# Edge sums and maxima by node: parts of 20, 60 and 20 batches, gathers of 128 rows, mended rows as a block

## The chip, the cores and the metric

One core of a Trainium2 chip runs the kernel. A core has TensorE (PE, matmul), VectorE (DVE), ScalarE (ACT), GpSimd (POOL) and SyncE (SP); all issue DMAs here. The metric is the device time of one execution in microseconds, median of several. Before the change it is 1207.63 us (three runs, 1206.93 to 1208.21).

## The reference

A graph has 3125 nodes and 103,125 edges; an edge has a source node and 32 attributes. For each node the edges that have it as source are summed, their maximum is taken, and their mean. A two-layer network works on the 97 numbers, and its result is added to the node's own 64 features and normalised.

```python
row = edge_index[0]
seg_sum = jax.ops.segment_sum(edge_attr, row, num_segments=N)
seg_max = jax.ops.segment_max(edge_attr, row, num_segments=N)
cnt = jax.ops.segment_sum(ones, row, num_segments=N)
seg_mean = seg_sum / jnp.maximum(cnt, 1.0)
seg_max = jnp.where(cnt > 0, seg_max, 0.0)
h = jnp.concatenate([seg_sum, seg_max, seg_mean, u[batch]], axis=1)
h = jax.nn.relu(h @ W1 + b1)
x = _layernorm(x + h @ W2 + b2)
```

The edges are not in the order of `src`, so the kernel sorts them by it.

## The kernel before, in words

**Batches and parts.** A tile is 128 edges, a batch is 8 tiles, a group 10 batches. There are 100 batches and a rest of 6 tiles (the last of 85 edges). `PARTS` divides the groups into three parts, each sorted and reduced for itself: 2, 5 and 3 groups, so 20, 50 and 30 batches. Part s has M[s] tiles and its own tensors in HBM: `sorted_s` (edges in order of node), `scanned_s` (running sum and maximum of each edge, 64 floats, 256 B a row).

**Stages.** "count" makes a histogram of a part's keys by one-hot matrices (VectorE) and matmuls, whose running sum says where each node starts and ends; ScalarE writes this table to HBM and reads it back by node ("load"), 125 partitions of 25 nodes. "place" works out, batch by batch, the place of every edge in its part (TensorE, ScalarE and VectorE; VectorE's last step is `place`). POOL then scatters the batch's rows to `sorted`, one indirect DMA for each tile of 128 rows (`scatter_tile`). VectorE may be at most ten batches ahead, the size of the ring `place`; `scattered` counts retired batches. "heads" marks on the part's 128 x M[s] grid where a node begins, and computes from each node's end the row that holds its result (`at_n`). "scan" reads the sorted edges in chunks of up to 134 columns (`xs`, two buffers), runs 32 sum scans and 32 maximum scans over each, and ScalarE writes the result (`rs`, two buffers) to `scanned`. A chunk after the first carries on from the one before it ("chained").

**Mending.** A node's edges may go over from one partition to the next. "carry" computes for each partition what came over from those before it. "mend" gathers one row of each partition, the one in which that node ends (POOL, 128 rows, `mend_rows`), VectorE adds the carry, and "put" scatters the 128 rows back to where they came from (POOL, `put_rows`). Only then may the part's results be gathered.

**Gathers and end.** `fetch_nodes` gathers the results by node, one indirect DMA of 125 rows for each j in 0 to 24, part after part: 75 in all. "join" adds parts 0 and 1. The nodes of part 2 arrive in eight blocks of 4, 4, 4, 3, 3, 3, 2 and 2 columns; each goes through transposes, two matmul layers and the normalisation while the next is gathered. Matmuls whose result nobody reads (`keep_warm`) stand between. SyncE writes the first six blocks as one transfer of 656 KB, the last two as one of 125 KB.

**The order of the work.** `PLAN` is the program order of VectorE, TensorE and ScalarE; `POOL_PLAN` that of POOL. They are written by hand, and each engine runs its own in order, waiting on semaphores. SyncE's order is a loop over parts: the edge rows of a part's groups (and of the next group), then the part's chunks. Each engine's queue is in order, so whatever stands behind a waiting instruction waits too.

Of the kernel before, what the change touches and what calls it, by code (L numbers as in the profile page):

```python
# [22 lines left out]
F32 = mybir.dt.float32  # L23
# [3 lines left out]
U32 = mybir.dt.uint32  # L27
# [26 lines left out]
PARTS = [2, 5, 3]  # L54
# [15 lines left out]
for _m in M:  # L70
# [21 lines left out]
        ("load", 1), ("place", 20, 25), ("mend", 0), ("place", 25, 30), ("count", 2), ("place", 30, 33), ("heads", 1),  # L92
        ("place", 33, 35), ("place", 35, 40),
        ("scan", 1, 0), ("place", 40, 42), ("scan", 1, 1), ("place", 42, 45),
        ("scan", 1, 2), ("carry", 1), ("place", 45, 46), ("load", 2), ("place", 46, 47), ("mend", 1),
        ("place", 47, 50), ("rest",), ("heads", 2), ("residual",), ("scan", 2, 0), ("scan", 2, 1), ("carry", 2),
# [4 lines left out]
POOL_PLAN = [("scatter", 0, 2), ("scatter", 2, 4), ("mend", 0), ("scatter", 4, 5), ("put", 0),  # L101
             ("scatter", 5, 7), ("scatter", 7, 9), ("mend", 1), ("scatter", 9, 10),
             ("rest",), ("put", 1), ("fetch", 0, 0, 1), ("landed",), ("fetch", 0, 1, NODE_J), ("fetch", 1, 0, EARLY_J),
             ("mend", 2), ("fetch", 1, EARLY_J, NODE_J - 2), ("put", 2), ("fetch", 1, NODE_J - 2, NODE_J),
             ("fetch", 2, 0, NODE_J)]
# [9 lines left out]
def gnn_kernel(nc, x, src, edges, u, w1, b1, w2, b2, out):  # L115
    sorted_d = [nc.dram_tensor(f"sorted_{s}", [P * M[s], FE], F32, kind="Internal").ap() for s in range(NP_)]
    scanned_d = [nc.dram_tensor(f"scanned_{s}", [P * M[s] + 1, FR], F32, kind="Internal").ap() for s in range(NP_)]
# [6 lines left out]
    with ExitStack() as ctx:  # L124
# [52 lines left out]
        end_n = sb("end_n", [NODE_P, NP_, NODE_J])  # L177
        cnt_n = sb("cnt_n", [NODE_P, NP_, NODE_J])
        has_n = sb("has_n", [NODE_P, NP_, NODE_J])
        at_f = sb("at_f", [NODE_P, NODE_J])  # L180
        beg_n = sb("beg_n", [NODE_P, NODE_J])
        hp_n = sb("hp_n", [NODE_P, NODE_J])
        hc_n = sb("hc_n", [NODE_P, NODE_J])
        at_n = sb("at_n", [NODE_P, NP_, NODE_J], U32)
# [22 lines left out]
        got = sb("got", [NODE_P, NP_ - 1, NODE_J, FR])  # L207
        feat = sb("feat", [NODE_P, NODE_J, 3 * FE])
# [130 lines left out]
        def _(sp):  # L339
# [72 lines left out]
            sp.wait_ge(out_done, 32)  # L412
# [3 lines left out]
        def _(pool):  # L416
# [45 lines left out]
            def mend_rows(s):  # L462
# [3 lines left out]
                for par in range(2):  # L466
# [4 lines left out]
                    out=mended[:, s, :], out_offset=None, in_=scanned_d[s],  # L471
# [18 lines left out]
            for step in POOL_PLAN:  # L490
# [14 lines left out]
                elif step[0] == "landed":  # L505
                    retire(N_GROUPS, 0, RT)
                elif step[0] == "mend":
                    mend_rows(step[1])
                elif step[0] == "put":
                    put_rows(step[1])  # L510
                elif step[0] == "fetch":
                    fetch_nodes(*step[1:])
# [3 lines left out]
        def _(act):  # L516
# [58 lines left out]
            for step in PLAN:  # L575
# [7 lines left out]
                elif step[0] == "load":  # L583
                    s = step[1]
                    act.wait_ge(table_out, 32 * (s + 1))
                    act.dma_start(end_n[:, s, :], by_partition(ends_d[s][0:N_NODES])).then_inc(table_in, 16)
                    act.dma_start(cnt_n[:, s, :], by_partition(counts_d[s][0:N_NODES])).then_inc(table_in, 16)
# [18 lines left out]
                elif step[0] == "scan":  # L606
# [5 lines left out]
                                  rs[:, k % 2, 0:b - a, :].rearrange("p a b -> p (a b)")).then_inc(rs_out[k % 2], 16)  # L612
                elif step[0] == "carry" and step[1] == 0:
# [35 lines left out]
        def _(pe):  # L649
# [138 lines left out]
            for k in range(NB + 2):  # L788
# [19 lines left out]
                if k < NB:  # L808
# [12 lines left out]
        def _(dve):  # L821
# [84 lines left out]
            def late_constants():  # L906
# [4 lines left out]
                v.memset(cnt_all[:, :], 0.0)  # L911
                v.memset(blank[:, 0:FE], 0.0)
# [15 lines left out]
            for step in PLAN:  # L928
# [74 lines left out]
                elif step[0] == "heads":  # L1003
# [5 lines left out]
                    st.inc(v.tensor_tensor(cnt_all[:, :], cnt_all[:, :], cnt_n[:, s, :], ALU.add))  # L1009
                    st.wait(dve)  # L1010

                    st.inc(v.tensor_scalar(hp_n[:, :], beg_n[:, :], 1.0 / M[s], 0.5 / M[s] - 0.5, ALU.mult, ALU.add))

                    st.inc(v.tensor_tensor(at_f[:, :], at_f[:, :], has_n[:, s, :], ALU.mult))
                    st.wait(dve)
                    st.inc(v.tensor_scalar(hp_n[:, :], hp_n[:, :], ROUND, ROUND, ALU.add, ALU.subtract))
                    v.tensor_scalar(at_n[:, s, :], at_f[:, :], float(P * M[s]), None, ALU.add)
                    st.wait(dve)
# [7 lines left out]
                    for j in range(NODE_J):  # L1026
                        if j % RING_J == 0 and rings >= 1:
                            dve.wait_ge(heads_used, rings)
                        v.tensor_scalar(head_p[:, j % RING_J, :], ramp[0:NODE_P, 0:P], hp_n[:, j:j + 1], None, ALU.is_equal)
                        ins = v.tensor_scalar(head_c[:, j % RING_J, 0:M[s]], ramp[0:NODE_P, 0:M[s]], hc_n[:, j:j + 1], None,  # L1030
# [177 lines left out]
```

## Time and profile before

| | |
|---|---|
| median of 3 runs | 1207.63 us |
| the profiled execution | 1209.06 us, its span 1207.0 |
| POOL busy | 899.8 us (75%), 916 instructions |
| DVE busy | 756.5 us (63%) |
| PE, ACT busy | 584.1 us (48%), 390.3 us (32%) |
| mean granted TensorE clock | 0.555 |
| DMA | 71.49 MB, mean 59 GB/s |

The span is the time from the first to the last instruction; the device's own time is a little longer. Busy time counts only execution, so an engine that is busy for three quarters can still be the one that everything waits for, when the rest is the gap between its own instructions. In the rows below, L439 is line 439 of the kernel before; "issue" means that the engine waited for nothing that the profile shows. A row in order of time gives start, duration, engine, line, operation, written tile<-read tiles, and in brackets the idle time before it with what ended it.

### The profile page before, as it was taken

Reading aid. Unit: us, or ns where it says so; the run is one execution under the profiler, and the core shown is the slowest. Engines: PE = TensorE matmul, PEld = TensorE weight load, DVE = VectorE, ACT = ScalarE, POOL = GpSimd, SP = SyncE. Lnnn points to the kernel's source line nnn. Section 1 sums busy time; section 2 is a strip of 40 time slices with the busy share of each in tenths; the row PEclk is TensorE's granted clock in tenths of the full one; section 3 lists DMA queues with packets and bytes.
Section 4 is the critical chain, followed back from the end, with each engine's and each line's share of the span. In section 5 each row is a group of like instructions: output and inputs, shape, how many; then the busy total and the mean of one; then the engine's idle time right before and its main releaser. Section 6 shows DMA issues by size and latency. Waiting matters only on the chain.

```text
span 1207.0 us, 20217 instructions
## 1 busy us (share of the span) xinstructions
PE 584.1 (48%) x5866; PEld 504.5 (42%) x5869; DVE 756.5 (63%) x1935; ACT 390.3 (32%) x1891; POOL 899.8 (75%) x916
## 2 busy tenths in 40 slices
PE   6877466744457644444665754051614072000065
PEld 5766356634457634443653754041614071000023
DVE  8788599778877534337976743489793177019513
ACT  6666300623346533330151643041514060000012
POOL 4677777777777777777777777777777777777773
PEclk9986555555555555555565555555655555555576
DMA  2001101031230101101011010453231010044411
GB/s 87 13 13 34 34 13 35 15 122 50 85 123 13 35 14 34 35 13 36 14 35 35 13 35 13 180 231 124 92 153 40 14 39 13 13 150 166 147 22 36
DMA packets 37505, 71.49 MB, mean 59 GB/s; under 512 B 18523, under 2 KB 31881, under 8 KB 35670
## 3 DMA queue, kind: packets, MB, share of 16 engines
q1 hardware_dynamic: 5446, 28.50, 7.1%
q0 software_dynamic: 29584, 15.94, 5.7%
q10 hardware_dynamic: 2432, 26.57, 5.5%
q8 instruction: 16, 0.26, 0.1%
q14 instruction: 27, 0.22, 0.1%
HBM read 30.27 MB, written 40.59 MB: 59 GB/s over the span
## 4 chain that ended last, share of the span: by engine, by line
POOL 65%; issue 26%; DVE 5%; PE 2%; DMA 1%; POOLq 1%; ACT 0%; DVEq 0%
POOL sorted L439 61%; POOL got L485 3%; DVE rs L1078 2%; DVE rs L1080 2%; DVE hot_c L827 1%; PE misc_p L657 1%; DMA sorted<-rows,place 1%; PE match L806 0%; POOL mended L470 0%; DMA got<-scanned,at_n 0%; PE entry_p L796 0%; POOL scanned L476 0%; PE steps_p L796 0%; POOLq L454 0%; POOLq L451 0%
## 5 line engine op out<-in xcount | busy, mean ns | idle before, releaser
L439 POOL DMA_INDIRECT sorted<-rows,place x806 | 789.1, 979 | 257.1 <-issue 244.5
L538 ACT ACTIVATE rank_of<-match 128x128 bf16<-128x128 f32 x806 | 209.6, 291 | 390.5 <-PE match L686 242.3
L685 PE MATMUL match<-hot_t 128*128 128x128 bf16 x806 | 170.6, 300 | 112.2 <-ACT hot_t L527 112.1
L693 PE MATMUL entry_p<-part,hot_t 95*128 95x33 bf16 x806 | 112.9, 242 | 208.3 <-DVE part L865 208.3
L693 PEld LDWEIGHTS entry_p<-part,hot_t 95*128 95x128 bf16 x806 | 97.9, 124 | 217.9 <-DVE part L865 217.6
L538 ACT ACTIVATION_READ_ACCUMULATOR rank_of<-match 128x1 f32 x806 | 180.2, 224 | 0.0
L686 PE MATMUL match<-before,ident_b 128*128 128x128 bf16 x806 | 173.0, 303 | 0.0
L685 PEld LDWEIGHTS match<-hot_t 128*128 128x128 bf16 x806 | 111.5, 141 | 135.7 <-issue 129.0
L527 ACT COPY hot_t<-hot_tp 128x1024 bf16<-128x1024 bf16 (+1 forms) x101 | 102.0, 1010 | 44.6 <-PE hot_tp L674 43.9
L877 DVE TENSOR_TENSOR place<-base,rank 128x8 f32 (+2 forms) x101 | 17.1, 169 | 156.3 <-POOLq L446 129.1
L686 PEld LDWEIGHTS match<-before,ident_b 128*128 128x128 bf16 x806 | 114.4, 142 | 0.6 <-issue 0.3
L694 PE MATMUL entry_p<-part,hot_t 95*128 95x33 bf16 x806 | 113.0, 242 | 0.0
L657 PE MATMUL misc_p<-hot_c 128*95 128x33 bf16 x798 | 82.6, 248 | 51.0 <-DVE hot_c L831 47.9
L674 PE MATMUL hot_tp<-ident_b,hot 128*128 128x128 bf16 x806 | 101.8, 305 | 0.0
L694 PEld LDWEIGHTS entry_p<-part,hot_t 95*128 95x128 bf16 x806 | 100.2, 128 | 0.0
L657 PEld LDWEIGHTS misc_p<-hot_c 128*95 128x95 bf16 x798 | 71.4, 189 | 62.5 <-DVE hot_c L831 37.5
L522 ACT COPY steps<-steps_p 95x264 f32<-95x264 f32 (+1 forms) x101 | 38.0, 376 | 179.8 <-PE steps_p L668 179.7
L827 DVE TENSOR_TENSOR hot_c<-const_p,hi_b 128x760 bf16<-128x760 f32 x100 | 93.3, 938 | 3.7 <-PE misc_p L657 2.2
L827 DVE TENSOR_TENSOR hot<-const_p,hi_b 128x760 bf16<-128x760 f32 (+1 forms) x101 | 94.9, 939 | 0.0
L674 PEld LDWEIGHTS hot_tp<-ident_b,hot 128*128 128x128 bf16 x806 | 83.7, 147 | 0.0
L668 PE MATMUL steps_p<-hot 128*95 128x33 bf16 x806 | 82.6, 269 | 1.0
L859 DVE TENSOR_TENSOR_SCAN runs<-const_p,steps 95x297 f32<-95x297 f32 x101 | 78.0, 772 | 3.5
(165 smaller groups left out, 878.5 us busy)
## 6 DMA issues: line engine op xcount, KB each, us to landing
sorted<-rows,place POOLq DMA_INDIRECT x806
scanned<-rs ACTq DMA_DIRECT2D x3, 4288.0 KB
rows<-in_edge_attr SPq DMA_DIRECT2D x20, 640.0 KB
xs<-sorted SPq DMA_DIRECT2D x3, 2144.0 KB, 9.3
scanned<-rs ACTq DMA_DIRECT2D x2, 2560.0 KB
scanned<-rs ACTq DMA_DIRECT2D x1, 4224.0 KB
scanned<-rs ACTq DMA_DIRECT2D x1, 3584.0 KB
xs<-sorted SPq DMA_DIRECT2D x2, 1280.0 KB, 9.3
```

Of the source, the lines that this page charges most:

```text
L439: pool.indirect_dma_start(out=sorted_d[s], out_offset=bass.IndirectOffsetOnAxis(ap=place[0:n, slot, t:t + 1], axis=0), in_=rows[0:n, slot, ...
L527: nc.scalar.copy(hot_t[:, par, 0:nt, :].rearrange("p a b -> p (a b)"), hot_tp[:, 0:nt * P]).then_inc(hot_t_ready, 1)
L538: ins = nc.scalar.activation(rank_of[:, par, t, :], match[h][:, (t % (BT // 2)) * P:(t % (BT // 2) + 1) * P], ACT.Relu, accum_out=rank[:, ...
L657: ins = nc.tensor.matmul(misc_p[0:HI, 0:LO], one_hot[:, par, t, 0:HI], one_hot[:, par, t, HI:P], start=first and t == 0, stop=final and t ...
L668: ins = nc.tensor.matmul(by_tile[:, :, t], hot[:, par, t, 0:HI], hot[:, par, t, HI:P], start=True, stop=True)
L674: ins = nc.tensor.transpose(hot_tp[:, t * P:(t + 1) * P], hot[:, par, t, :], ident_b[:, :])
L685: nc.tensor.matmul(o, hot_t[:, par, t, :], hot_t[:, par, t, :], start=True, stop=False)
L686: ins = nc.tensor.matmul(o, ident_b[:, :], before[:, :], start=False, stop=True)
L693: nc.tensor.matmul(o, hot_t[0:HI, par, t, :], part1[0:HI, par, :, t], start=True, stop=False)
L694: ins = nc.tensor.matmul(o, hot_t[0:HI, par, t, :], part2[0:HI, par, :, t], start=False, stop=True)
L827: ins = v.tensor_tensor(dst[:, 0:nt, 0:HI], ramp_p.unsqueeze(1).to_broadcast([P, nt, HI]), hi_b[:, bass.ds(c, nt)].unsqueeze(2).to_broadca ...
L859: v.tensor_tensor_scan(flat(runs), keep_p[0:HI, :], flat(steps), 0.0, ALU.mult, ALU.add).then_inc(dve_step, 1)
```

## The change

The parts become 2, 6 and 2 groups: 20, 60 and 20 batches. `PLAN` is reordered to fit: part 1's four chunks of 120 columns are scanned between pairs 45 and 48 (a pair is two batches), part 2's two have 134 and 32 columns, and "mend 1" stands behind "residual". In `POOL_PLAN` "mend 1" stands behind the rest, and the three "put" steps are gone.

A mended row is no longer scattered back. `scanned_s` gets 128 rows more at its end, and ScalarE writes the 128 mended rows there as one plain copy. "heads" therefore computes, with eight more small vector instructions or so, whether a node begins in an earlier partition than it ends in; if so `at_n` points to the block at the end. The tables by node, `got` and `feat` have 128 partitions instead of 125; the last three hold count zero and point to the blank row, so that each node gather has 128 rows. The result is written by block, eight transfers, the last two of 64 KB each.

```diff
-PARTS = [2, 5, 3]
+PARTS = [2, 6, 2]
-             ("mend", 2), ("fetch", 1, EARLY_J, NODE_J - 2), ("put", 2), ("fetch", 1, NODE_J - 2, NODE_J),
+             ("mend", 2), ("fetch", 1, EARLY_J, NODE_J), ("fetch", 2, 0, NODE_J)]
...
-    scanned_d = [nc.dram_tensor(f"scanned_{s}", [P * M[s] + 1, FR], F32, kind="Internal").ap() for s in range(NP_)]
+    scanned_d = [nc.dram_tensor(f"scanned_{s}", [P * M[s] + 1 + P, FR], F32, kind="Internal").ap() for s in range(NP_)]
...
-        end_n = sb("end_n", [NODE_P, NP_, NODE_J])
+        end_n = sb("end_n", [P, NP_, NODE_J])
...
-        got = sb("got", [NODE_P, NP_ - 1, NODE_J, FR])
-        feat = sb("feat", [NODE_P, NODE_J, 3 * FE])
+        got = sb("got", [P, NP_ - 1, NODE_J, FR])
+        feat = sb("feat", [P, NODE_J, 3 * FE])
...
-            cuts = [0, NB - 2, NB]
-            for k in range(2):
-                a, b = blocks[cuts[k]][0], blocks[cuts[k + 1] - 1][1]
-                sp.wait_ge(o_ready, cuts[k + 1])
+            for k, (a, b) in enumerate(blocks):
+                sp.wait_ge(o_ready, k + 1)
                 sp.dma_start(out.rearrange("(p j) f -> p j f", p=NODE_P)[:, a:b, :], o_s[:, a:b, :]).then_inc(out_done, 16)
...
-            def put_rows(s):
-                pool.wait_ge(mend_done, s + 1)
-                pool.indirect_dma_start(
-                    out=scanned_d[s], out_offset=bass.IndirectOffsetOnAxis(ap=mend_at[:, s:s + 1], axis=0),
-                    in_=mended[:, s, :], in_offset=None).then_inc(mend_out, 16)
...
+                elif step[0] == "mend":
+                    s = step[1]
+                    act.wait_ge(mend_done, s + 1)
+                    act.dma_start(scanned_d[s][P * M[s] + 1:P * M[s] + 1 + P, :], mended[:, s, :]).then_inc(mend_out, 16)
...
+                v.memset(end_n[:, :, :], 0.0)
+                v.memset(cnt_n[:, :, :], 0.0)
...
+                    st.inc(v.tensor_tensor(over_n[:, :], tail_n[:, :], hp_n[:, :], ALU.is_gt))
+                    st.inc(v.scalar_tensor_tensor(far_n[:, :], tail_n[:, :], 1.0, at_f[:, :], ALU.add, ALU.subtract))
+                    st.wait(dve)
+                    st.inc(v.tensor_tensor(far_n[:, :], far_n[:, :], over_n[:, :], ALU.mult))
+                    st.wait(dve)
+                    st.inc(v.tensor_tensor(at_f[:, :], at_f[:, :], far_n[:, :], ALU.add))
```

**POOL, behind the last full batch.** Before: (the first row is the rest's six scatters; `mended` the gather for mending, `scanned<-mended` the put, `feat` and `got` the node gathers)

```order
L439 DMA sorted<-rows,place 31488x32 x6
L476 DMA scanned<-mended,mend_at 51201x64
L485 DMA feat<-scanned,at_n 125x64 x25
L485 DMA got<-scanned,at_n 125x64 x20
L470 DMA mended<-scanned,mend_at 128x64
L485 DMA got<-scanned,at_n 125x64 x3
L476 DMA scanned<-mended,mend_at 31489x64
L485 DMA got<-scanned,at_n 125x64 x27
```

After:

```order
L438 DMA sorted<-rows,place 21248x32 x6
L469 DMA mended<-scanned,mend_at 128x64
L478 DMA feat<-scanned,at_n 128x64 x25
L478 DMA got<-scanned,at_n 128x64 x20
L469 DMA mended<-scanned,mend_at 128x64
L478 DMA got<-scanned,at_n 128x64 x30
```

The puts are gone, the mend of part 1 has come behind the rest, and the node gathers have 128 rows.

**SyncE, from part 1's chunks to part 2's.** Before: (`xs<-sorted` is a chunk, `rows` edge rows for the batches)

```order
L381 DMA xs<-sorted 128x4288 x2
L381 DMA xs<-sorted 128x4224
L391 UNCONDITIONAL_BRANCH
L391 ISA
L357 ISA
L357 DMA rows<-in_edge_attr 128x1280
L357 ISA
L357 DMA rows<-in_edge_attr 128x1280
L391 REGISTER_ALU
L391 COMPARE_AND_BRANCH
L396 DMA rows<-in_edge_attr 128x160
L398 DMA rows<-in_edge_attr 85x32
```

After:

```order
L382 DMA xs<-sorted 128x3840 x4
L392 UNCONDITIONAL_BRANCH
L358 DMA rows<-in_edge_attr 128x1280 x2
L392 REGISTER_ALU
L392 COMPARE_AND_BRANCH
L397 DMA rows<-in_edge_attr 128x160
L399 DMA rows<-in_edge_attr 85x32
```

Three chunks stood ahead of the rows for groups 8 and 9 (two rounds of a loop); now four stand ahead of those for group 9 alone.

**SyncE, the end.** Before:

```order
L398 DMA rows<-in_edge_attr 85x32
L381 DMA xs<-sorted 128x4288
L381 DMA xs<-sorted 128x3584
L411 DMA out_nodes<-rs 125x1344
L411 DMA out_nodes<-rs 125x256
```

After:

```order
L382 DMA xs<-sorted 128x4288
L382 DMA xs<-sorted 128x1024
L410 DMA out_nodes<-rs 125x256 x3
L410 DMA out_nodes<-rs 125x192 x3
L410 DMA out_nodes<-rs 125x128 x2
```

The second chunk of part 2 has 1024 elements (32 columns of 32) in a partition instead of 3584, and the result leaves in eight transfers.

## Rows read from the trace of the kernel before

**Rows 1.** The page, part 4: the chain that ended last, shares by engine.

```profile
POOL 65%; issue 26%; DVE 5%; PE 2%; DMA 1%; POOLq 1%; ACT 0%; DVEq 0%
```

**Rows 2.** Waits of POOL: engine, line, waited for: us in total, times, longest.

```profile
POOL sorted L439 <- DVE place L877: 12.0, 2, 11.7
```

**Rows 3.** Groups: busy us, mean ns of one | idle us before, by releaser.

```profile
L439 POOL DMA_INDIRECT sorted<-rows,place x806 | 789.1, 979 | 257.1 <-issue 244.5 <-DVE place L877 12.0 <-DMA sorted<-rows,place 0.6
...
L827 DVE TENSOR_TENSOR hot_c<-const_p,hi_b 128x760 bf16<-128x760 f32 x100 | 93.3, 938 | 3.7 <-PE misc_p L657 2.2 <-issue 0.8 <-DVE lo_b L889 0.3
...
L485 POOL DMA_INDIRECT got<-scanned,at_n x50 | 60.5, 1211 | 15.2 <-issue 15.2
...
L485 POOL DMA_INDIRECT feat<-scanned,at_n x25 | 30.1, 1203 | 7.6 <-issue 7.3 <-DMA sorted<-rows,place 0.3
...
L476 POOL DMA_INDIRECT scanned<-mended,mend_at x3 | 3.0, 994 | 0.9 <-issue 0.9
L470 POOL DMA_INDIRECT mended<-scanned,mend_at x3 | 3.0, 988 | 0.9 <-issue 0.9
```

**Rows 4.** POOL in order of time (start us, us, instruction): first gather.

```profile
1073.50 1.23 POOL L485 DMA_INDIRECT feat<-scanned,at_n  x1 [0.31 <-DMA sorted<-rows,place]
```

**Rows 5.** VectorE: places of batches 20, 95 and 96.

```profile
215.39 0.17 DVE L877 TENSOR_TENSOR place<-base,rank 128x8 f32 x1 [0.33 <-DVE base L872]
...
972.49 0.17 DVE L877 TENSOR_TENSOR place<-base,rank 128x8 f32 x1 [0.35 <-DVE base L872]
...
978.01 0.17 DVE L877 TENSOR_TENSOR place<-base,rank 128x8 f32 x1 [0.33 <-DVE base L872]
```

**Rows 6.** POOL: first scatters of batches 20 and 96.

```profile
240.95 0.97 POOL L439 DMA_INDIRECT sorted<-rows,place  x1 [0.30 <-issue]
...
1022.87 0.96 POOL L439 DMA_INDIRECT sorted<-rows,place  x1 [0.30 <-issue]
```

**Rows 7.** VectorE: scans of parts 1 and 2, the last carry.

```profile
770.07 0.44 DVE L1078 TENSOR_TENSOR_SCAN rs<-misc_p,xs 128x134 f32<-128x134 f32 x1 [9.75 <-DMA xs<-sorted]
...
1081.63 0.44 DVE L1078 TENSOR_TENSOR_SCAN rs<-misc_p,xs 128x134 f32<-128x134 f32 x1 [56.16 <-issue]
...
1103.36 0.45 DVE L1078 TENSOR_TENSOR_SCAN rs<-misc_p,rs,xs 128x112 f32<-128x112 f32 x1
...
1124.91 0.43 DVE L1080 TENSOR_TENSOR_SCAN rs<-cap_p,rs,xs 128x112 f32<-128x112 f32 x1
...
1130.71 0.22 DVE L1108 COPY carry<-misc_p 128x64 f32<-128x64 f32 x1 [0.46 <-PE misc_p L772]
```

**Rows 8.** DMA issues: tiles, queue, count, KB each, median us to landing.

```profile
xs<-sorted SPq DMA_DIRECT2D x1, 2112.0 KB, 19.5
...
out_nodes<-rs SPq DMA_DIRECT2D x1, 656.2 KB
...
scanned<-mended,mend_at POOLq DMA_INDIRECT x3, 2.2
```

**Rows 9.** VectorE in order of time: join of part 1, the third mend.

```profile
1142.64 0.82 DVE L1143 TENSOR_TENSOR feat<-feat,got 125x640 f32<-125x640 f32 x1 [11.71 <-DMA got<-scanned,at_n]
...
1145.20 0.18 DVE L1114 TENSOR_TENSOR mended<-mended,carry 128x32 f32<-128x32 f32 x1
```

**Rows 10.** Order of time: last gather, its use, last vector instruction.

```profile
1188.10 1.20 POOL L485 DMA_INDIRECT got<-scanned,at_n  x1 [0.30 <-issue]
...
1190.98 0.23 DVE L1158 TENSOR_TENSOR feat<-feat,got 125x64 f32<-125x64 f32 x1 [0.67 <-DMA got<-scanned,at_n]
...
1198.70 0.29 DVE L1184 TENSOR_TENSOR rs<-rs,rstd 125x128 f32<-125x128 f32 x1
```

**Rows 11.** Waits of SyncE.

```profile
SPq L124 <- DMA out_nodes<-rs: 7.3, 1, 7.3
```

**Rows 12.** Stretches: length, busy of five engines, PEclk, DMA share, GB/s.

```profile
1171.00:1178.00 7.00, 6.05 (x21) 4.29 (x22) 2.29 (x9) 1.57 (x3) 5.55 (x5) 0.54 0.12 21
1178.00:1185.00 7.00, 5.07 (x28) 3.06 (x26) 1.99 (x9) 3.08 (x8) 5.48 (x5) 0.97 0.11 21
```

More of the change, by code:

```diff
@@ L91 @@
         ("scan", 0, 0), ("place", 15, 17), ("scan", 0, 1), ("carry", 0), ("place", 17, 20),
[L92 to L96, printed above, removed]
+        ("load", 1), ("place", 20, 25), ("mend", 0), ("place", 25, 33), ("count", 2), ("place", 33, 36), ("heads", 1),
+        ("place", 36, 40), ("place", 40, 45),
+        ("scan", 1, 0), ("place", 45, 46), ("scan", 1, 1), ("place", 46, 47), ("scan", 1, 2), ("place", 47, 48),
+        ("scan", 1, 3), ("carry", 1), ("load", 2),
+        ("place", 48, 50), ("rest",), ("heads", 2), ("residual",), ("mend", 1), ("scan", 2, 0), ("scan", 2, 1), ("carry", 2),
         ("join", 1, 0), ("mend", 2), ("join", 1, 1)]
 EARLY_J = 20
-POOL_PLAN = [("scatter", 0, 2), ("scatter", 2, 4), ("mend", 0), ("scatter", 4, 5), ("put", 0),
-             ("scatter", 5, 7), ("scatter", 7, 9), ("mend", 1), ("scatter", 9, 10),
-             ("rest",), ("put", 1), ("fetch", 0, 0, 1), ("landed",), ("fetch", 0, 1, NODE_J), ("fetch", 1, 0, EARLY_J),
-             ("mend", 2), ("fetch", 1, EARLY_J, NODE_J - 2), ("put", 2), ("fetch", 1, NODE_J - 2, NODE_J),
-             ("fetch", 2, 0, NODE_J)]
+POOL_PLAN = [("scatter", 0, 2), ("scatter", 2, 4), ("mend", 0), ("scatter", 4, 6), ("scatter", 6, 8), ("scatter", 8, 10),
+             ("rest",), ("mend", 1), ("fetch", 0, 0, 1), ("landed",), ("fetch", 0, 1, NODE_J), ("fetch", 1, 0, EARLY_J),
+             ("mend", 2), ("fetch", 1, EARLY_J, NODE_J), ("fetch", 2, 0, NODE_J)]
 BLOCKS = [4, 4, 4, 3, 3, 3, 2, 2]
@@ L175, in gnn_kernel @@
         rows = sb("rows", [P, GB, BT, FE])
-        end_n = sb("end_n", [NODE_P, NP_, NODE_J])
[L178 to L184, printed above, removed]
+        end_n = sb("end_n", [P, NP_, NODE_J])
+        cnt_n = sb("cnt_n", [P, NP_, NODE_J])
+        has_n = sb("has_n", [P, NP_, NODE_J])
+        at_f = sb("at_f", [P, NODE_J])
+        beg_n = sb("beg_n", [P, NODE_J])
+        hp_n = sb("hp_n", [P, NODE_J])
+        hc_n = sb("hc_n", [P, NODE_J])
+        tail_n = sb("tail_n", [P, NODE_J])
+        over_n = sb("over_n", [P, NODE_J])
+        far_n = sb("far_n", [P, NODE_J])
+        at_n = sb("at_n", [P, NP_, NODE_J], U32)
         blank = sb("blank", [1, FR])
@@ L470, in mend_rows @@
                 pool.indirect_dma_start(
-                    out=mended[:, s, :], out_offset=None, in_=scanned_d[s],
+                    out=mended[:, s, :], out_offset=None, in_=scanned_d[s][0:P * M[s], :],
                     in_offset=bass.IndirectOffsetOnAxis(ap=mend_at[:, s:s + 1], axis=0)).then_inc(mend_in, 16)
-            def put_rows(s):
-                pool.wait_ge(mend_done, s + 1)
-                pool.indirect_dma_start(
-                    out=scanned_d[s], out_offset=bass.IndirectOffsetOnAxis(ap=mend_at[:, s:s + 1], axis=0),
-                    in_=mended[:, s, :], in_offset=None).then_inc(mend_out, 16)
             def fetch_nodes(s, j0, j1):
```

39 lines of the change are left out of this document (21 added, 18 removed).

## The prediction

> **What bounds the kernel now.** I read the chain of waits first: GpSimd (POOL) is 65% of it and "issue", mostly the 0.3 us between two of its instructions, another 26% [rows 1]. Then POOL's own waits: beside those 0.3 us it waits once for a result, 11.7 us for the first batch's places; afterwards it never stands still for another engine [rows 2]. So the time is the count of POOL's DMA issues, times their pitch, plus what follows the last. The costliest groups give the pitches [rows 3], busy plus idle over the count: a scatter of 128 rows (789.1 + 257.1 - 11.7) / 806 = 1.284 us; a gather of 125 rows (60.5 + 15.2) / 50 = 1.514 and (30.1 + 7.6) / 25 = 1.508; the gather of mended rows, 128 rows of the same 256 B, (3.0 + 0.9) / 3 = 1.30; the scatter of mended rows 1.30. POOL's order of time shows the node gathers starting at 1073.50 [rows 4] and the last at 1188.10; vector work ends at 1198.99 [rows 10]; then SyncE waits 7.3 us for the result's transfers [rows 11]. Span 1207.0; the profiled execution took 1209.06, 1.4 above the median of 1207.63.
>
> **The change, part by part.**
>
> 1. Block of mended rows. POOL loses three indirect scatters: 3 x 1.30 = 3.9 us. "mend 1" only moves from among the scatters to behind them: no change in the count. The rows now go out by ScalarE's queue as plain copies.
>
> 2. Gathers of 128 rows, 75 of them. The nearest row is the mended gather, same source, same row size, 128 rows: 1.30 against 1.512 [rows 3], so 0.21 x 75 = 15.9 us saved. The bounds: 0.228 each by the scatter's 1.284, 17.1 us; or nothing, if the 0.2 us came from something other than the row count. I take 15.9. The three blank rows more per gather are in the nearest row's price.
>
> 3. VectorE before the gathers. "count 1" handles 60 batches instead of 50; 10 more, each two instructions of which the larger takes 0.94 us [rows 3], so 9 to 19 us; I take 12, as the other has a third of its columns, and 1 for two memsets and the eight small vector instructions added to "heads". Batch 20 was placed at 215.39 and POOL took it at 240.95 [rows 5, 6]: a margin of 25 us becomes 13. Covered.
>
> Part 1 now ends at batch 79, not 69, and has four scan chunks of 120 columns, not three of 134, 134 and 132. The first scan of part 1 started at 770.07 [rows 7]; ten batches are 80 x 1.284 = 102.7 us of POOL, less 1.3 for a scatter gone: it starts at about 871.5. A chunk of 134 costs 21.7 us unchained (1081.63 to 1103.36), one of 112 chained 22.0 (to 1125.34), so 120 columns about 20 and three times 23. A pair of batches is 11.1 (2 x 5.53, [rows 5]), the carry 5.6 (1125.34 to 1130.93). Batch 96 is placed after four chunks, three pairs, the carry and itself: 871.5 + 20 + 69 + 33 + 5.6 + 5.5 = 1004.6. POOL reaches it at 1022.87 - 2.6 = 1020.3 [rows 6], the 2.6 for two issues gone or moved behind. The margin of 45 us (978.18 to 1022.87) falls to about 16, not below zero. SyncE loads the last group's rows only after it has issued the fourth chunk, which waits for the second scan's end, near 926; a chunk that ran beside a write took 19.5 us [rows 8], the rows come by 950, and POOL needs them near 958. Covered, by 8 us, the thinnest cover. If it is gone, each late microsecond is one of the total.
>
> 4. The tail of part 2. First gather at 1073.50 - 2.6 = 1070.9; 45 gathers at 1.30 to the third mend at 1129.4; five more; part 2's gathers could start at 1137.2. They need the mended block written. Its carry is early: the last scan has 32 columns, not 112, so between 6 and 22 us instead of 22.0; with the start 2.6 earlier it is ready by 1118, 11 us ahead of POOL. Then: the 20th gather of part 1 starts at 1128.1 and lands 2.9 later [rows 10], join and mend on VectorE take 2.7 (1142.64 to 1145.38, [rows 9]), and the write lands about 2.2 after issue, as the indirect one does [rows 8]: 1136.2. POOL, woken, needs under 1 us. Stall between 0 and 2; I take 0.5.
>
> 5. After the last gather, which then starts at about 1137.7 + 24 x 1.30 = 1168.9. Before, 2.9 us until it landed and 8.0 until vector work ended (1190.98 to 1198.99, [rows 10]). The gathers now come 14% closer, so TensorE has less time per block. In 1171 to 1178, granted 0.54 of the clock (mostly the 1.2 GHz level), it was busy 6.05 of 7 us; in 1178 to 1185, granted 0.97 (2.4 GHz), 5.07 of 7 with a third more instructions [rows 12]. At the high level it keeps up; at the low one 86% of the time was filled already, so with 14% less of it nothing is left for its waits on the other engines, and the blocks slip. From nothing to 7 us; I take 2, between the two stretches.
>
> 6. Result by blocks. Today 656 KB and then 125 KB leave within 1.2 us, and SyncE waits 7.3 [rows 8, 11]. Afterwards only the last block of two nodes, 64 KB, is left to write at the end, behind the two before it. A write of 32 KB lands 2.2 after issue [rows 8]; I take 2.6, so 4.7 saved. Ends: 5.1 saved, or none if the blocks queue up.
>
> The Trainium skill speaks against this edit: DMA: Bandwidth & Descriptors, Rules for kernel authors, says many small transfers should be made into one large one, as under 64 KB one pays mostly overhead. By its fit (Anatomy of one DMA: about 2.0 us plus bytes at 436 GB/s) the large transfer would cost 3.5 us and the last small one 2.15, an estimate that gives 1.4 us instead of 4.7. The trace's 7.3 us disagrees with that fit, and decides.
>
> Sum: -3.9 - 15.9 + 0.5 + 2.0 - 4.7 = -22.0 us. From 1209.06 profiled, 1187.1; from the median 1207.63, 1185.6.
>
> **The rivals.**
>
> TensorE becomes the bound of the tail: the clock stays at 1.2 GHz through part 2's blocks and the slip is 5 to 7 us, not 2. For it: the kernel's mean clock is 0.555, and the stretch at the low level was already nearly full. Against: the next one had the high level [rows 12]. Gives 1189 to 1191.
>
> The result's blocks queue one behind the other (the mechanism behind the skill's rule on small transfers): the end stays at 7.3 us after the last vector instruction. For: all go by one queue from 125 partitions. Against: they are 5 us apart early on. Gives 1190.
>
> A 128-row gather costs what the 125-row one does, so that the change doesn't do what it says: only 3.9 and 4.7 remain, and no denser tail, 1207.6 - 8.6 = 1199. For: the gather differs from the mended one in destination. Against: rows 3, where two different 128-row forms agree within 0.02.
>
> Slower than before: POOL starves at batch 96 because VectorE's stages stand in a row. If the loads of chunks two to four were exposed, each at 19.5 us [rows 8], 58 us come on top of 1004.6: 42 late, 1185.6 + 42 = 1228. It decides against the change once VectorE loses 16 + 22 = 38 us between batches 80 and 96. Against: the two x buffers let a load start a scan and a pair ahead, 34 us, and only the first scan of part 1 waited for its load before (9.75 us, [rows 7]).
>
> A milder form, some 5 to 12 us lost there or at the last group's rows: 1191 to 1198.
>
> **How the numbers follow.** Forecast case 1181 to 1188.5: 0.63. TensorE bound 0.12. Queued result 0.05. Mild starving 0.07. No gain of the gathers 0.04. Slower 0.03. Better than 1181 (no slip, no stall, a still cheaper end, 1.284 per gather) 0.06. Time 1185.6, range 1180 to 1193: it takes in the clock and the queued result and leaves out about 0.15. A difference of 0.2%, 2.4 us, is what can be told from none. Faster 0.96; the same 0.01; slower 0.03.
>
> **What would show it.** Groups: 75 gathers at about 990 ns, not 1205; no indirect scatter of mended rows. POOL's waits: no idle over 0.4 us between batch 0 and the gathers of part 2, where one of up to 2 us may stand before the first. VectorE's place of batch 96 near 1005 and POOL's near 1020. SyncE's last wait 2 to 3 us. From the last gather's landing to the last vector instruction 8 to 12 us, with TensorE's rows in it at one or the other level. It is wrong if POOL shows a wait for a place or for rows, if gathers stay at 1.2 us, or if the end holds 7 us.

## The result, and the profile after

| | before | changed |
|---|---|---|
| median, us | 1207.72 (four runs, 1206.93 to 1208.21) | 1180.08 (four runs, 1178.61 to 1182.62) |
| the profiled execution, us | 1209.06, span 1207.0 | 1178.61, span 1176.8 |
| first node gather starts | 1073.50 | 1070.96 |
| last node gather starts | 1188.10 | 1165.43 |
| last vector instruction ends | 1198.99 | 1173.81 |
| SyncE's last wait | 7.3 | 2.3 |
| POOL, DVE busy | 899.8, 756.5 | 877.8, 768.6 |

The changed kernel takes 0.9774 of the time, 95% interval 0.9755 to 0.9793: 27.6 us less, where 22.0 were forecast. The time of 1180.08 lies at the very edge of the range from 1180 to 1193. In two later sets of five runs the ratio was 0.9764 (0.975 to 0.9778) and 0.9765 (0.9751 to 0.9778), with medians of 1178.70 and 1178.51, just outside it.

What bounds the kernel has not changed. The page's chain of waits, shares by engine, answers to [rows 1]:

```profile
POOL 66%; issue 24%; DVE 5%; PE 1%; POOLq 1%; DMA 1%; DVEq 1%; ACT 0%
```

GpSimd's groups, columns as in [rows 3]:

```profile
L438 POOL DMA_INDIRECT sorted<-rows,place x806 | 789.1, 979 | 257.1 <-issue 243.9 <-DVE place L873 12.6 <-DMA sorted<-rows,place 0.6
L478 POOL DMA_INDIRECT got<-scanned,at_n x50 | 47.9, 957 | 15.2 <-issue 15.2
L478 POOL DMA_INDIRECT feat<-scanned,at_n x25 | 23.8, 951 | 7.6 <-issue 7.3 <-DMA sorted<-rows,place 0.3
```

The 806 scatters are the same to the tenth. The 75 gathers went from 90.6 us busy to 71.7, with the same idle time, and the group of scattered mended rows is gone. POOL's waits, as in [rows 2]:

```profile
POOL sorted L438 <- DVE place L873: 12.6, 4, 11.7
...
POOL mended L469 <- issue: 0.9, 3, 0.3
```

The one wait of 11.7 us is that for the first batch, as before; all others are 0.3 us, the usual gap between two of POOL's instructions. So no cover was lost.

The places at which the kernel can be cut, in order of time (start us, us, instruction, in brackets the idle time before it):

```profile
1069.65 1.00 POOL L469 DMA_INDIRECT mended<-scanned,mend_at  x1 [0.30 <-issue]
...
1070.96 0.96 POOL L478 DMA_INDIRECT feat<-scanned,at_n  x1 [0.30 <-DMA sorted<-rows,place]
...
1127.53 0.95 POOL L469 DMA_INDIRECT mended<-scanned,mend_at  x1 [0.31 <-issue]
...
1131.60 0.33 ACTq L608 DMA_DIRECT2D scanned<-mended  x1
...
1135.27 0.95 POOL L478 DMA_INDIRECT got<-scanned,at_n  x1 [0.30 <-issue]
...
1165.43 0.98 POOL L478 DMA_INDIRECT got<-scanned,at_n  x1 [0.30 <-issue]
...
1168.28 0.22 DVE L1166 TENSOR_TENSOR feat<-feat,got 125x64 f32<-125x64 f32 x1 [1.28 <-DMA got<-scanned,at_n]
...
1173.52 0.29 DVE L1192 TENSOR_TENSOR rs<-rs,rstd 125x128 f32<-125x128 f32 x1
```

They answer to [rows 4, 9, 10]. Profile against profile, the span's 30.2 us are these four:

- up to the first gather: 1073.50 to 1070.96, 2.5 us (two indirect scatters of mended rows);
- from the first gather's start to the last one's: 114.6 to 94.5, 20.1 us (the third of those scatters, 1.3, and the gathers);
- from the last gather's start to the end of vector work: 10.9 to 8.4, 2.5 us;
- from there to the end of the span: 8.0 to 3.0, 5.0 us. SyncE's last wait, which answers to [rows 11]:

```profile
SPq L122 <- DMA out_nodes<-rs: 2.3, 1, 2.3
```

The two executions that were profiled differ by 30.5 us, the medians by 27.6: that of before was 1.3 above its median, that of after is the fastest of its four and 1.5 below. How far profiles of one kernel differ, and where, is told with the experiment on TensorE's clock below.

### The profile page after: what moved, and what is told of

Its sections match the earlier page's. It is cut to its first block, busy times and chain, and to the rows that moved or that the text cites. A ratio compares the mean times of both kernels' runs of the same rounds, so it can differ in the third digit from the quotient of the medians.

```text
span 1176.8 us, 20277 instructions
## 1 busy us (share of the span) xinstructions
PE 586.0 (50%) x5866; PEld 504.7 (43%) x5869; DVE 768.6 (65%) x2019; ACT 390.5 (33%) x1891; POOL 877.8 (75%) x913
## 4 chain that ended last, share of the span: by engine, by line
POOL 66%; issue 24%; DVE 5%; PE 1%; POOLq 1%; DMA 1%; DVEq 1%; ACT 0%
POOL sorted L438 60%; POOL got L478 4%; DVE hot_c L823 3%; POOL feat L478 2%; DVE hot_c L827 1%; PE misc_p L653 1%; DMA sorted<-rows,place 1%; DVEq L940 0%; POOL mended L469 0%; DMA got<-scanned,at_n 0%; DVEq L827 0%; POOLq L450 0%; POOLq L453 0%; POOLq L445 0%; POOLq L444 0%
## 5 line engine op out<-in xcount | busy, mean ns | idle before, releaser
L438 POOL DMA_INDIRECT sorted<-rows,place x806 | 789.1, 979 | 257.1 <-issue 243.9
L681 PE MATMUL match<-hot_t 128*128 128x128 bf16 x806 | 173.5, 304 | 112.6 <-ACT hot_t L518 112.6
L682 PE MATMUL match<-before,ident_b 128*128 128x128 bf16 x806 | 176.0, 307 | 0.0
```

Of the source, the lines that this page charges most:

```text
L438: pool.indirect_dma_start(out=sorted_d[s], out_offset=bass.IndirectOffsetOnAxis(ap=place[0:n, slot, t:t + 1], axis=0), in_=rows[0:n, slot, ...
L681: nc.tensor.matmul(o, hot_t[:, par, t, :], hot_t[:, par, t, :], start=True, stop=False)
L682: ins = nc.tensor.matmul(o, ident_b[:, :], before[:, :], start=False, stop=True)
```

## The experiments

Each ratio is to the kernel before on the same chip, and two kernels are compared by their ratios. The changed kernel has 0.9774, 0.9764 and 0.9765.

### Gathers of 125 rows again

In the changed kernel, only the rows of the node gathers are those of before.

```diff
-    out=got[:, s - 1, j, :] if s else feat[:, j, 0:FR], ...
-    in_offset=bass.IndirectOffsetOnAxis(ap=at_n[:, s, j:j + 1], axis=0))
+    out=got[0:NODE_P, s - 1, j, :] if s else feat[0:NODE_P, j, 0:FR], ...
+    in_offset=bass.IndirectOffsetOnAxis(ap=at_n[0:NODE_P, s, j:j + 1], axis=0))
```

> The changed kernel, but each node gather has 125 rows again (tables and block of mended rows as changed). Theory A: the 75 gathers are issued back to back and each costs its pitch, so 75 x (1.51 - 1.255) = 19 us come back, plus 0.4 as such a gather lands 2.9 instead of 2.5 us after its start: 1199 to 1200. TensorE then has more time for each block, which may give back up to 2. Theory B: the change gained by the new order of the parts, with the gathers hidden in part behind the scans of part 2: less than 8 us come back.

Measured: 1200.62 us, ratio 0.9927 (0.9909 to 0.9945), 0.0153 above the changed kernel, which is 18.5 us. Its groups of gathers:

```profile
L478 POOL DMA_INDIRECT got<-scanned,at_n x50 | 60.6, 1211 | 15.2 <-issue 15.2
L478 POOL DMA_INDIRECT feat<-scanned,at_n x25 | 30.1, 1205 | 7.6 <-issue 7.3 <-DMA sorted<-rows,place 0.3
```

Both are back at the old 1.21 us, with everything else of the change in place. The row count alone makes the gain of 0.25 us each, and none of the other edits does. Its third mended gather, the only one of 128 rows among those of 125, took 0.97 us.

### What a gather costs by its rows

The first four gathers of part 0 have 128 rows, then come three each of 127, 125, 120, 112, 96, 80 and 64. The partitions above are left out of part 0's results; `feat` is set to zero at the start for them.

```diff
+    n = P if s else [P, 127, 125, 120, 112, 96, 80, 64][max(0, (j - 1) // 3)]
-    out=got[:, s - 1, j, :] if s else feat[:, j, 0:FR], ... ap=at_n[:, s, j:j + 1]
+    out=got[0:n, s - 1, j, :] if s else feat[0:n, j, 0:FR], ... ap=at_n[0:n, s, j:j + 1]
...
+    v.memset(feat[:, :, 0:FR], 0.0)
```

> The changed kernel; of part 0's gathers j 0 to 3 have 128 rows, then three each have 127, 125, 120, 112, 96, 80 and 64 rows, so that its last partitions get no value from part 0. Theory A (the number of DMA engines is the largest number up to 16 that divides the rows, as the Trainium skill says in DMA: Bandwidth & Descriptors, Why a DMA increments its semaphore by 16 and not by 1): 127 rows (one engine) are the dearest, above 1.2 us; 125 (five engines) 1.20; 120 (fifteen) near 0.95; 112, 96, 80 and 64 at or below 0.95. Theory B (16 rows to each of eight GpSimd cores, any count that is no multiple of 16 is dear): 127, 125 and 120 all 1.2, the rest at or below 0.95. Theory C (anything but all 128 rows is dear): all but the first four 1.2.

Measured, a single run, 1187.38 us. The order of time on POOL, one row for each count, from 128 at the top down to 64 (the gathers of one count agree within 0.03 us):

```profile
1077.81 0.95 POOL L479 DMA_INDIRECT feat<-scanned,at_n  x1 [0.30 <-issue]
...
1081.94 2.54 POOL L479 DMA_INDIRECT feat<-scanned,at_n  x1 [0.30 <-issue]
...
1089.15 1.21 POOL L479 DMA_INDIRECT feat<-scanned,at_n  x1 [0.30 <-issue]
...
1093.45 0.98 POOL L479 DMA_INDIRECT feat<-scanned,at_n  x1 [0.30 <-issue]
...
1097.26 0.94 POOL L479 DMA_INDIRECT feat<-scanned,at_n  x1 [0.30 <-issue]
...
1099.73 0.91 POOL L479 DMA_INDIRECT feat<-scanned,at_n  x1 [0.30 <-issue]
1100.94 0.92 POOL L479 DMA_INDIRECT feat<-scanned,at_n  x1 [0.31 <-issue]
...
1103.38 0.90 POOL L479 DMA_INDIRECT feat<-scanned,at_n  x1 [0.31 <-issue]
```

One row less than 128 costs 1.6 us more, and half the rows save 0.05. So the price goes neither by rows nor by a step at 128. Theory A holds and the others fall. The order of the prices is that of the largest divisor of the count that is not over 16: 16 for 128, 112, 96, 80 and 64 (0.95 down to 0.90), 15 for 120 (0.98), 5 for 125 (1.21), 1 for 127 (2.54).

This is the rule of the Trainium skill, DMA: Bandwidth & Descriptors, "Why a DMA increments its semaphore by 16 and not by 1": a DMA is spread over as many engines as the largest number up to 16 that divides the outermost dimension of both its sides. The trace agrees with it: its four levels, 16, 15, 5 and 1 engines, come out in this order of price. By that rule one engine gets 4 to 8 of the rows at the counts from 64 to 120 and at 128, 25 at 125, and 127 at 127. From 0.95 us at 8 rows to 2.54 at 127 it is 0.013 us for each row more on one engine, which would give 1.18 at 25 rows (measured 1.21) and 0.90 at 4 (measured 0.90); this is an estimate from these rows and that rule. That the time spent on POOL follows from the number of engines stays an inference: the rows show POOL's time, not the engines.

### The old parts and the old order

The changed kernel with parts of 20, 50 and 30 batches and the order of before, without the scatters of mended rows.

```diff
-PARTS = [2, 6, 2]
+PARTS = [2, 5, 3]
...
-             ("rest",), ("mend", 1), ("fetch", 0, 0, 1), ...
+             ("scatter", 5, 7), ("scatter", 7, 9), ("mend", 1), ("scatter", 9, 10),
+             ("rest",), ("fetch", 0, 0, 1), ...
```

> The changed kernel with parts of 20, 50 and 30 batches and the order of stages of the kernel before (without the puts). Theory A: POOL's count of issues is the same, but part 2 has 112 columns instead of 32 in its last scan, so its write of the scanned rows ends near 1134 while POOL reaches the third mend at about 1127.5; POOL stands still some 7 us there and the time is 1186 to 1189. Theory B: only the number of issues and their pitch count, and the division of the parts is neutral: 1179 to 1182.

Measured: 1191.74 us (1186.99 to 1193.94), ratio 0.9855 (0.9838 to 0.9871): 9.8 us above the changed kernel. The order of time around the third mended gather (L604 is ScalarE's write of a scanned chunk; the second of its two was issued at 1101.42 + 22.44 = 1123.86):

```profile
1101.42 22.44 ACTq L604 DMA_DIRECT2D scanned<-rs  x2
...
1128.56 0.22 DVE L1117 COPY carry<-misc_p 128x64 f32<-128x64 f32 x1 [0.46 <-PE misc_p L769]
...
1134.71 1.20 POOL L470 DMA_INDIRECT mended<-scanned,mend_at  x1 [7.38 <-issue]
```

POOL stands still for 7.4 us. The carry was ready 5.9 us before it went on, so it is not what POOL waited for. The gather of mended rows also waits until the last chunk is in HBM, and this chunk has 112 columns; its packets moved from 1124.4 to 1133.5. In the changed kernel the last chunk has 32 columns and its write was issued at 1112.4, 15 us before POOL came:

```profile
1100.66 11.77 ACTq L603 DMA_DIRECT2D scanned<-rs  x2
```

The stall is the whole difference up to the last gather (1172.95 against 1165.43, 7.5 us), and the cause that theory A named is there. Its time of 1186 to 1189 fits the profiled execution, 1186.99, but not the median. Of the 9.8 us by the ratios the stall explains about 7.5; the profiled execution, the fastest of the four, is 4.8 us below their median, and what held up the other three is open.

### Only the 128-row gathers, in the kernel before

The reverse of the experiments above: the kernel before, with tables and gathers of 128 partitions and nothing else.

```diff
-        at_n = sb("at_n", [NODE_P, NP_, NODE_J], U32)
+        at_n = sb("at_n", [P, NP_, NODE_J], U32)
...
-        got = sb("got", [NODE_P, NP_ - 1, NODE_J, FR])
-        feat = sb("feat", [NODE_P, NODE_J, 3 * FE])
+        got = sb("got", [P, NP_ - 1, NODE_J, FR])
+        feat = sb("feat", [P, NODE_J, 3 * FE])
```

> The kernel before with one part of the change: tables and gathers of 128 rows; parts, order, puts and the two result transfers stay. Theory A: the gathers save 75 x 0.256 = 19.2, but POOL then reaches the third mend near 1130, while the scanned rows of part 2 are written near 1136.5, so some 7 us of standing still take part of it back: 12 us below the kernel before, plus up to 2 for the tail at the high level, ratio 0.988 to 0.990. Theory B: the gathers alone bring their full 19 us, ratio 0.984, and the other parts only the rest.

Measured: 1195.10 us (1194.09 to 1195.72), ratio 0.9891 (0.9876 to 0.9906), 12.4 us below the kernel before by the medians and 13.2 by the ratio. POOL's waits, and SyncE's last:

```profile
POOL mended L470 <- issue: 7.3, 3, 6.7
...
SPq L124 <- DMA out_nodes<-rs: 7.4, 1, 7.4
```

The gathers bring their 18.8 us here too (961 and 952 ns). But POOL, 10 us earlier at the third mend, meets a chunk that is still being written. It stands still for 6.4 us beyond its usual 0.3, and the mended gather and the next one, issued while VectorE joins parts 0 and 1, take 1.40 and 1.29 us instead of 0.95 (in the changed kernel one gather, 1.17, meets the join). So 7.2 us of the gain are lost. The profiled execution's span is 13.1 us shorter than that of the kernel before: 11.7 between the first gather and the last (18.8 less the stall), 2.8 in the tail behind the last gather, and 1.3 the other way ahead of the first gather.

The change of parts is thus no gain of its own; it is what lets the gathers keep theirs. The first experiment shows it from the other side: with the new parts and gathers of 125 rows, the ratio of 0.9927 is 8.8 us below the kernel before, and the three indirect scatters (3.9) and the end (5.0) fill that without the parts. What is left between this kernel and the changed one is 0.9891 - 0.9764, 15.3 us, and its terms are the stall 7.0 (7.2 less the 0.2 of that one gather), the three indirect scatters 3.9 and the end 5.1 (7.4 against 2.3): 16.0, within the intervals of the two ratios.

### The result in two transfers

In the changed kernel, the result is written as before, the first six blocks together and then the last two.

```diff
-            for k, (a, b) in enumerate(blocks):
-                sp.wait_ge(o_ready, k + 1)
+            cuts = [0, NB - 2, NB]
+            for k in range(2):
+                a, b = blocks[cuts[k]][0], blocks[cuts[k + 1] - 1][1]
+                sp.wait_ge(o_ready, cuts[k + 1])
```

> The changed kernel with the result in two transfers (656 and 125 KB) as before. Theory A: the wait for the result after the last vector instruction goes from 2.3 back to 7.3 us, 1185. Theory B: the transfers by block are hidden or paid elsewhere (they share the DMA engines with the gathers), so that less than 2.5 us come back: 1180 to 1182.5.

Measured: 1186.13 us (1181.26 to 1187.18), ratio 0.9805 (0.9789 to 0.9821), 3.7 us above the changed kernel's first ratio and 4.9 above its second. SyncE's last wait:

```profile
SPq L122 <- DMA out_nodes<-rs: 7.1, 1, 7.1
```

7.1 against 2.3: the 4.8 us of theory A. The trace shows what fills them. The large transfer can start only when the last of its six blocks is done, and that is 1.1 us before vector work ends at 1171.62.

```profile
1170.51 1.42 SPq L412 DMA_DIRECT2D out_nodes<-rs  x2
```

From 1171.5 to 1178.5 the DMA engines then move 109 GB/s at a share of 0.31. In the kernel before, whose end is the same, the stretches behind its vector work, which ends at 1198.99, show it too (columns as in [rows 12]):

```profile
1200.00:1203.00 3.00, 0.00 (x0) 0.00 (x0) 0.00 (x0) 0.00 (x0) 0.00 (x0) 0.50 0.31 120
1203.00:1205.00 2.00, 0.00 (x0) 0.00 (x0) 0.00 (x0) 0.00 (x0) 0.00 (x0) 0.50 0.30 97
```

So nearly all of the result's 800,000 B still have to leave when the work is done, at 109 GB/s, while in the changed kernel six of the eight blocks have been written or are under way by then. The DMA share of 0.31 is what five of the sixteen engines make when they are always busy.

The rule of the Trainium skill that spoke against this edit (DMA: Bandwidth & Descriptors, Rules for kernel authors: gather small transfers into a large one) is met with the opposite result here, at the end of a kernel that makes its result block by block; the eight writes are 62.5 to 125 KB each. By the skill's fit (the same page, Anatomy of one DMA, taken on GpSimd's DMAs) the 656 KB would be 3.5 us. The skill's divisor rule gives 125 partitions only five engines, and the share of 0.31 agrees. With that, the estimate for both transfers is 2.0 + 800,000 / (436,000 x 5 / 16) = 7.9 us; from the first issue to the end of the wait it was 8.5 (from 1170.51 to 1170.51 + 1.42 + 7.1, about 1179.0). No run here tried the result from 128 partitions.

### TensorE's clock in the tail

The changed kernel without the matmuls whose result nobody reads, and with more of them ahead of the blocks. The changed kernel itself ran beside them, five times each.

```diff
-WARM_0, WARM = 18, 4
+WARM_0, WARM = 0, 0
```

and, in the third,

```diff
-WARM_0, WARM = 18, 4
+WARM_0, WARM = 32, 4
```

> The changed kernel itself, as the measure for the three beside it: 0.977 of the kernel before, by every theory.

> The changed kernel without any of the matmuls whose result nobody reads. In the changed kernel's profile 8.4 us lie between the start of the last gather and the last vector instruction, against 10.9 before, with TensorE at the high level throughout. Theory A (the level of TensorE's clock set the length of this tail, and the denser gathers kept TensorE busy enough for the high level): without these matmuls TensorE is idle more and gets the low level; the tail is 11 or longer and the time 2 to 4 us above the changed kernel. Theory B (the tail is a chain of latencies in which TensorE's level hardly counts): tail and time within 1 us of the changed kernel, or shorter by the matmuls that no longer stand ahead of the transposes.

> The changed kernel with 32 instead of 18 such matmuls ahead of the first block, enough to reach the first block's transposes. Theory A: the high level comes earlier and more surely, so that the runs lie at or below the best of the changed kernel, 1 to 2 us below its median. Theory B: no change, or up to 2 us more where they delay the first block's transposes (the later blocks catch up, so probably none).

Measured: the changed kernel 1178.70 us (1176.49 to 1181.38), ratio 0.9764 (0.975 to 0.9778); without the matmuls 1181.97 (1181.54 to 1182.47), 0.9785 (0.9772 to 0.9799); with 32 of them 1179.58 (1177.35 to 1179.69), 0.9761 (0.9748 to 0.9774). The stretches, columns as in [rows 12] (PE, PEld, DVE, ACT, POOL busy), of the changed kernel in this set:

```profile
1150.00:1160.00 10.00, 8.29 (x47) 5.13 (x47) 3.31 (x13) 4.65 (x11) 7.56 (x9) 1.00 0.16 30
1160.00:1168.00 8.00, 6.71 (x33) 4.96 (x33) 4.84 (x22) 3.42 (x11) 3.01 (x4) 0.79 0.22 59
1168.00:1174.00 6.00, 1.11 (x6) 0.58 (x5) 2.73 (x13) 1.82 (x7) 0.00 (x0) 0.95 0.25 72
```

and without the matmuls:

```profile
1150.00:1160.00 10.00, 9.40 (x29) 5.87 (x29) 3.38 (x14) 3.16 (x7) 7.72 (x8) 0.50 0.15 26
1160.00:1168.00 8.00, 7.92 (x25) 4.90 (x23) 4.17 (x17) 3.38 (x9) 4.75 (x5) 0.50 0.24 57
1168.00:1174.00 6.00, 5.05 (x18) 3.61 (x17) 2.55 (x11) 2.77 (x11) 0.00 (x0) 0.50 0.13 37
```

Fewer instructions fill more time. Without the matmuls TensorE stays at 0.50, the 1.2 GHz level, is busy 9.40 of 10 and 7.92 of 8 us, and the blocks queue up behind it. The order of time on VectorE shows the last three blocks 2.6 us apart, each waiting for TensorE:

```profile
1169.83 0.35 DVE L1178 TENSOR_TENSOR rs<-x_s,entry_p 125x192 f32<-125x192 f32 x1 [1.31 <-PE entry_p L792]
...
1172.44 0.29 DVE L1178 TENSOR_TENSOR rs<-x_s,steps_p 125x128 f32<-125x128 f32 x1 [1.44 <-PE steps_p L792]
...
1175.04 0.29 DVE L1178 TENSOR_TENSOR rs<-x_s,entry_p 125x128 f32<-125x128 f32 x1 [1.50 <-PE entry_p L792]
```

From the last gather's start to the end of vector work it is 11.9 us against 8.9, and each of the five runs is slower than each of the five of the changed kernel (by the medians 3.3 us, by the ratios 2.5, whose intervals overlap a little). Of the 5.4 us between the spans of the two profiles, 3.0 are this tail; 2.2 arose before the first gather (1070.75 against 1068.54), where the 806 scatters took 788.9 us against 786.8. Theory A, by which the level of the clock sets the tail, holds. More of these matmuls raise 1150 to 1168 to 1.00 throughout, and the 1 to 2 us that theory A gave them are not there: in this kernel, more of the high level ahead of the last blocks wins nothing.

The profiles also show where runs of one kernel differ. In three of the changed kernel the first gather starts at 1070.96, 1068.54 and 1070.44, as the scatters take 789.1, 786.8 and 788.6 us; their tails take 8.4, 8.9 and 8.1. Most of the difference between them thus lies ahead of the tail.

### The last block of one node group, and both

```diff
-BLOCKS = [4, 4, 4, 3, 3, 3, 2, 2]
+BLOCKS = [4, 4, 4, 3, 3, 2, 2, 2, 1]
```

The second of the two new kernels also has `WARM_0` at 32. The changed kernel ran beside them.

> The changed kernel again, beside the two versions that follow, on their chip. Every theory: a ratio to the kernel before of 0.976 to 0.978, the last gather's start to VectorE's last end 8.4 to 8.9 us, and SyncE's wait at the end 2.3 us.

> The changed kernel with its 25 target-node groups in blocks of 4, 4, 4, 3, 3, 2, 2, 2, 1 instead of its own blocks, nothing else: the last block holds one group. Theory A: what follows the last landing is set by how much the last block holds, so a block of one shortens the stretch from the last gather to VectorE's last end by about 0.5 us and the last write by some 0.2 us: 0.5 to 1 us below the changed kernel. Theory B: one more block adds an issue and a bank's turn for what the shorter last block saves: no difference that five rounds show (under 0.5 us).

> The version of the nine blocks and, besides, 32 warming matmuls in place of the changed kernel's number ahead of the tail. Theory A: with TensorE at 2.4 GHz for longer, the shorter last block is all that is left and the two add up: about 1 us below the changed kernel. Theory B: the tail is bound by the gathers' pitch on GpSimd, which neither touches: within 0.5 us of the changed kernel.

Measured: the changed kernel 1178.51 us, ratio 0.9765 (0.9751 to 0.9778); nine blocks 1177.82, 0.9753 (0.974 to 0.9767); nine blocks and 32 matmuls 1177.48, 0.9755 (0.9742 to 0.9769). SyncE's last wait with nine blocks, 2.1 in the changed kernel of this set:

```profile
SPq L122 <- DMA out_nodes<-rs: 1.7, 1, 1.7
```

The shorter last write is there, 0.4 us. The stretch from the last gather's start to the end of vector work did not shrink (8.2 against 8.1). The medians are 0.7 and 1.0 us lower, which is what theory A expected, but the intervals overlap over most of their length: five runs don't tell it from theory B. No version is shown to be faster than the changed kernel.

## Why the prediction was right, and where it was not

The forecast of faster held, and the size fell short. That the time lies inside the stated range, by 0.08 us, is luck: the two later sets fall below 1180. In the prediction's own list it is the case "better than 1181", which had a chance of 0.06, and not the forecast case with 0.63; all four things that this case names came: no slip, no stall, a cheaper end, and gathers below 1.284 us. By its own sum the profiled execution was to be 1187.1 and was 1178.6; the 8.5 us between them are the terms below.

1. Scatters of mended rows: as forecast. The first gather starts at 1070.96, forecast 1070.9.

2. Gathers: right in the mechanism, mis-sized. 0.21 us each became 0.25 (1.208 to 0.956 busy, the same 0.3 between), so 18.9 us instead of 15.9, and more than the bound of 17.1. The nearest row was the mended gather at 988 ns, a mean of three. In the trace after, the same instruction takes 1.00 right behind scatters, 0.95 among 128-row gathers, and in the experiment with 125 rows 0.97 between those. So its neighbours seem to be part of the price, though these are single instructions and no run tested it. The scatter's 979 ns were no lower bound for a gather.

3. Covers before the gathers: all held. Batch 20 is placed at 227.5 and scattered from 239.8, a margin of 12, forecast 13. The first scan of part 1 starts at 870.51 (871.5), chunks after the first take 23.05 (23); the place of batch 96 is done at 999.1 (1004.6) and POOL takes it at 1020.30 (1020.3):

```profile
227.53 0.17 DVE L873 TENSOR_TENSOR place<-base,rank 128x8 f32 x1 [0.33 <-DVE base L868]
...
239.78 0.96 POOL L438 DMA_INDIRECT sorted<-rows,place  x1 [0.30 <-issue]
...
870.51 0.41 DVE L1086 TENSOR_TENSOR_SCAN rs<-misc_p,xs 128x120 f32<-128x120 f32 x1 [8.69 <-DMA xs<-sorted]
...
923.67 0.37 SPq L358 DMA_DIRECT2D rows<-in_edge_attr  x1
...
998.88 0.17 DVE L873 TENSOR_TENSOR place<-base,rank 128x8 uint32<-128x8 f32 x1
...
1020.30 0.97 POOL L438 DMA_INDIRECT sorted<-rows,place  x1 [0.31 <-issue]
```

The margin is 21 us, not 16: between two chunks VectorE needs 10.0 us for a pair (890.16 to 900.17), where 11.1 was taken from two places beside each other. The last group's rows were issued at 923.67, forecast 926, and POOL never waited for rows. The rival that starves POOL fell with this.

4. The third mend and part 2: no stall, where 0.5 was taken. POOL came at 1127.53, 1.9 before the forecast 1129.4 by the cheaper gathers, and the gathers of part 2 follow without a gap at 1135.27. The write of the mended block was issued 3.7 us before that. The working named only the carry as what the third mend waits for. The old parts show that its tighter condition is the last chunk's write, which the shorter chunk brings forward by the same stroke. The conclusion held; that reason was missing. The step's sum was also off by a little: its terms, 1128.1 + 2.9 + 2.7 + 2.2, make 1135.9 and not 1136.2.

5. The tail: this step failed. It took +2.0 us (0 to 7) on top of the 10.9 from the last gather's start to the end of vector work; it was 8.4, 2.5 less. The step read the clock in 1171 to 1185 and took the 8.0 us behind the last landing as given. Two stretches of the trace of before, which it did not use, hold what it needed:

```profile
1185.00:1192.00 7.00, 6.57 (x23) 4.89 (x25) 4.02 (x20) 2.30 (x7) 3.68 (x3) 0.52 0.12 19
1192.00:1199.00 7.00, 4.00 (x14) 2.84 (x13) 3.29 (x16) 2.93 (x10) 0.00 (x0) 0.50 0.02 7
```

The tail of before already stood at the low level, 1.2 GHz. That of the changed kernel had the high one:

```profile
1163.00:1169.00 6.00, 4.52 (x26) 3.04 (x28) 3.95 (x19) 2.77 (x8) 2.80 (x3) 1.00 0.26 69
1169.00:1174.00 5.00, 1.97 (x12) 1.30 (x10) 3.50 (x17) 2.46 (x9) 0.00 (x0) 0.90 0.18 50
```

The tail by the clock in it: 10.9 us (before, 0.52 and 0.50), 11.9 (without the matmuls, 0.50), 10.2 (gathers of 125 rows, 0.62 and 0.74), 8.9 (the changed kernel's second profile, 0.79 and 0.95), 8.4 (0.90 to 1.00), 8.1 (128-row gathers in the kernel before, 1.00). So the slip that the step reasoned out, from denser gathers at the low level, is some 1.0 us (11.9 against 10.9, one profile each, of kernels that also differ in the matmuls that nobody reads), not 5 to 7. The level is worth about 3, and it moved the other way: up, where the step feared that it stays low.

Why the changed kernel meets the high level there is not shown by itself, but it goes with the 128-row gathers. The ten profiles here that have them and these matmuls (18 or 32 of them) have tails, from the last gather's start to the end of vector work, of 7.8 to 8.9 us, at a mean granted clock from 0.78 to 1.00 over the tail; the two with 125-row gathers have 10.9 at 0.50 and 10.2 at 0.67. One of the ten is the kernel before with only its gathers changed (8.1). The times of five runs spread over 4.9 us in the changed kernel, 2.3 with more matmuls, and 0.9 in the kernel whose profile never leaves the low level in the tail. The level may have a part in that, but no run tested it, and the profiles of the changed kernel differ mostly ahead of the tail. The rival of a bound TensorE had the right resource, and a price for the low level that was too high.

6. Result by blocks: 5.0 us instead of 4.7; the wait was 2.3, forecast 2.6. The rival of queued transfers fell. The prediction puts that queueing behind the skill's rule on small transfers; the rule itself (DMA: Bandwidth & Descriptors, Rules for kernel authors) gives overhead as its reason. And the 7.3 us that the prediction holds against the fit for 656 KB are the wait for both transfers together, 781 KB.

Sum: 3.0 from the gathers, 0.5 from the stall, 4.5 from the tail and 0.3 from the end are 8.3 of the 8.5. By the medians it is 5.5 us, since the profiled execution before was above its median and that after below.

## What to carry to other kernels

Before an indirect DMA is given 125 or 127 rows, pad it to 128 or another multiple of 16 (tried here from 64 to 128, with rows of 256 B): here this was 19 of 28 us. A gain on the engine that everything waits for must be followed to the next thing that it now reaches too early: 19 us of cheaper gathers alone, with a tail 2.8 us shorter on top, were worth 12 to 13. When a tail is extrapolated, read the granted clock in that very stretch first, and treat a price taken from three instructions among others of another kind as a neighbour's price, not a bound.

## What the runs showed of the hardware

A gather of 127 rows of 256 B holds GpSimd for 2.54 us, one of 128 rows for 0.95, one of 64 for 0.90.

A result of 125 partitions left SBUF at 109 GB/s, with the DMA engines busy at 0.31 of sixteen.

Removing matmuls whose result nobody reads made TensorE busier (8.29 to 9.40 of 10 us) and the kernel 2.5 to 3.3 us slower, since the granted clock stayed at 0.50.
